# Row-wise weight sums, fold products in pairs, and a reordered opening and transition in a four-layer residual kernel

### Which function is being tuned?

```python
def modulated_linear(x, s, aff_w, aff_b, w, b):          # used twice in layer 0 (k and o)
    style = s @ aff_w.T + aff_b
    w_mod = w[None] * style[:, None, :]
    demod = rsqrt(sum(w_mod * w_mod, axis=2) + 1e-8)
    return einsum('bni,boi->bno', x, w_mod * demod[:, :, None]) + b
# layer 0: kx = modulated_linear(x, k); per token: attention of its 16 heads of 32 over
#          one another with q = k = v = kx; then modulated_linear(., o)
# layer 1: U = (cond @ W_dec + b_dec).reshape(B, 513, 30); param = U @ V (30 x 512)
#          out = x @ param[:, :-1] + param[:, -1]
# layer 2: styles = cond @ (affine_w / 16).T + affine_b
#          dcoefs = rsqrt(sum((weight * styles)**2) + 1e-8)
#          out = clip((x * styles) @ weight.T * dcoefs + bias, -256, 256)
# layer 3: six blocks (two chained layer norms with gathered rows, x plus each of three
#          condition MLPs, two more norms), weighted by softmax(aw), concatenated to 3072,
#          then silu(cat @ int_W1 + int_b1) @ int_W2 + int_b2 and a layer norm
x = x + layer0(x); x = x + layer1(x); x = x + layer2(x); x = x + layer3(x)
```

### What was edited?

The sums of squares of the three demodulations become two short steps: each of four products forms the row of sums of one 128-row block in its own 32 output rows (`row_sum`), ACT copies it, and four products with a selection matrix `pick` add the blocks and turn the row into columns (`column_sum`). The styles of the layer-0 output and of layer 2 are formed together in the same manner. R is formed in two column halves that DVE adds. The eight fold products become four steps of two batches in two half-column pairs, in two banks, at steps 29 to 32. The large MLP and output weights are loaded behind the third input tile; several small tasks of `prepare` stand in other steps; the U copy of the last round stands one step earlier. At the passage from the first part to the second, the first tile's transposition, norm and split are taken out of `refine` into `begin` and stand earlier, `low_rank(1)` on ACT and the first `x_product` on PE too, and GpSimd's first gathers stand later.

```diff
 def order(engine):
     yield "attend", T + 4
-    if engine in ("POOL", "SP"):
+    if engine == "SP":
         yield "refine", -2
     yield "split", "x"
     yield "chunk", 1
     yield "attend", T + 5
+    yield "first_end", 2                       # DVE: layer1_end(0, 2)
     yield "split", "t"
     yield "chunk", 2
     yield "chunk", 3
     yield "attend", T + 6
-    yield "lift", 1
-    if engine in ("PE", "POOL"):
-        yield "attend", T + 7
+    if engine == "POOL":
+        yield "refine", -2
+    if engine == "ACT":
+        yield "lift", 1
+    yield "begin", 0
+    if engine == "DVE":
+        yield "lift", 1
+    yield "attend", T + 7
+    if engine == "ACT":
+        yield "split", "s"
     yield "refine", -1
-    if engine not in ("PE", "POOL"):
-        yield "attend", T + 7
     if engine == "SP":
         yield "refine", 0
-    yield "split", "s"
+    if engine != "ACT":
+        yield "split", "s"
...
 # SP
-            for j, n in enumerate(MLPS):
-                sp.dma_start(mlp_w2[j][:, :, :], ...)
-            sp.dma_start(w_raw[1][:, :, :], ...)
-            sp.dma_start(table_at[0:MLP_ROWS, :], I["table_rows"])
+            sp.dma_start(aff[:, :, :], ...)          # was in step 4
...
             def prepare(s):
+                if s == 0:                           # behind the third input tile
+                    sp.dma_start(w_raw[1][:, :, :], ...)
+                    sp.dma_start(table_at[0:MLP_ROWS, :], ...)
+                    for j, n in enumerate(MLPS):
+                        sp.dma_start(mlp_w2[j][:, :, :], ...)
...
 # PE
+            def row_sum(wsq_):
+                for c in range(C):
+                    mm = nc.tensor.matmul(ps_x[LOW * c:LOW * c + LOW, :], sq_wide[:, c, :], wsq_[:, c, :], start=True, stop=True)
+                return mm
+            def column_sum():
+                for c in range(C):
+                    mm = nc.tensor.matmul(ps_first[:, c, :], row_sums[:, c * P:(c + 1) * P], pick[:, 0:B], start=True, stop=True)
+                return mm
...
-                nc.tensor.matmul(ps_x[:, :], u_t[low, c * P:(c + 1) * P], r_rows[low, :], start=True, stop=True).then_inc(a_mm, 1)
+            def fold_products(c):
...
+                for half in range(2):
+                    cols = slice(half * F // 2, (half + 1) * F // 2)
+                    for b, bank in enumerate((ps_x, ps_u)):
+                        low = slice(b * LOW, (b + 1) * LOW)
+                        mm = nc.tensor.matmul(bank[:, cols], u_t[low, c * P:(c + 1) * P], r_rows[low, cols], start=True, stop=True)
+                        if half == 1:
+                            mm.then_inc(a_mm, 1)
...
                 if s == -1:
-                    square_sums(nc, ps_squares[:, 0, :, :], w_sq[0], stsq_ko[:, 0, :, :]).then_inc(squares_step, 1)
+                    row_sum(w_sq[0]).then_inc(squares_step, 1)
+                    pe.wait_ge(consts_in, 16 * 4)
+                    pe.wait_ge(squares_step, 2)      # ACT copied the row
+                    column_sum().then_inc(squares_step, 1)
                 if s == 1:
+                    for j, weight in enumerate((affs[1], aff)):
+                        for c in range(S // P):
+                            at_row = LOW * (j * S // P + c)
+                            mm = nc.tensor.matmul(ps_x[at_row:at_row + LOW, :], cond_wide[:, c, :], weight[:, c, :], start=True, stop=True)
...
-                    for b in range(B):
-                        for c in range(S // P):
-                            mm = nc.tensor.matmul(ps_style_o[b], cond_bc[:, c, b, :], affs[1][:, c, :], ...)
-                    styles_turned(nc, ps_first[:, 1, :, :], affs[1], cond).then_inc(style_step, 1)
+                if s == 2:
+                    for b in range(B):
+                        nc.tensor.matmul(ps_style_o[b], select[:, b, :], row_sums[:, :], start=True, stop=True).then_inc(style_o_mm, 1)
+                    for c in range(C):
+                        mm = nc.tensor.matmul(ps_pairs[:, c, :, :], row_sums[:, c * P:(c + 1) * P], pick[:, B:3 * B], ...)
...
                 if s == 18:
                     for c in range(C):
-                        mm = nc.tensor.matmul(ps_x[0:B * LOW, :], v_t[:, c, :, :], raw[3][:, c, :], start=c == 0, stop=c == C - 1)
+                        half = slice(B * LOW * (c % 2), B * LOW * (c % 2 + 1))
+                        mm = nc.tensor.matmul(ps_x[half, :], v_t[:, c, :, :], raw[3][:, c, :], start=c < 2, stop=c >= 2)
...
 # ACT
+            def begin():
+                act.wait_ge(x3_ready, C)
+                act.wait_ge(a_stored[0], 16 * 2)
+                act.wait_ge(a_stored[1], 16 * 2)
+                nc.scalar.activation(hi["x3"][:, :, :], xt[0][:, :, 0:P], ACT.Copy).then_inc(hi_ready["x3"], 1)
+                act.wait_ge(k_done, T)
+                normalize(LN1, 0, xn[:, :], x3_turned)
             def refine(s, has):
+                if b == 0:
+                    low_rank(g)
...
 # DVE
-                if 26 <= s < 26 + 2 * C:
-                    fold_sum(s - 26)
-                if 27 <= s <= 30:
-                    fold_low(s - 27)
+                if FOLD_AT <= s < FOLD_AT + C:       # FOLD_AT = T - 3
+                    fold_sum(1, s - FOLD_AT)
+                if FOLD_AT < s <= FOLD_AT + C:
+                    fold_low(s - FOLD_AT - 1)
+                if FOLD_AT <= s < FOLD_AT + C:
+                    fold_sum(0, s - FOLD_AT)
+            def begin():
+                first_norm(0)
+                x3_low(0)
```

More of the change, by code:

```diff
@@ L154, in order, with run_order @@
         yield "refine", s
-def run_order(engine, attend, prepare, split, refine, lift=None, low_rank=None, chunk=None):
+def run_order(engine, attend, prepare, split, refine, lift=None, low_rank=None, chunk=None, begin=None, first_end=None):
     for kind, s in order(engine):
@@ L172, in run_order @@
             chunk(0, s)
+        elif kind == "begin" and begin:
+            begin()
+        elif kind == "first_end" and first_end:
+            first_end(0, s)
 SPLITS = ("x", "t", "s", "h", "out")
@@ L181, in body @@
     U_AT, ROUNDS = 5, -(-RANK // Q)
+    U_END = U_AT + 2 * (ROUNDS - 1)
     O_AT = 2 * G
+    FOLD_AT = T - 3
     SECOND = GROUPS // B
@@ L741, in prepare @@
                 if s == 5:
+                    pe.wait_ge(squares_step, 6)
+                    column_sum().then_inc(squares_step, 1)
+                if s == 6:
                     pe.wait_ge(mlp_step, 14)
@@ L779, in prepare @@
                 if s == 24:
+                    pe.wait_ge(raw_in[1], 16 * 2)
+                    table_product(4, 3)
                     pe.wait_ge(u_step, 10)
                     pe.wait_ge(wsq_ready, 1)
[L782 to L785, removed]
+                    pe.wait_ge(style_ready, 4)
+                    row_sum(wsq).then_inc(demod2_step, 1)
+                if s == 26:
+                    pe.wait_ge(raw_in[2], 16 * 2)
+                    table_product(5, 4)
                     pe.wait_ge(demod2_step, 2)
+                    column_sum().then_inc(demod2_step, 1)
                     for c in range(C):
@@ L841, in low_rank, with turn_x3, x_product @@
                 mm.then_inc(u_done, 1)
+            def turn_x3(b):
+                q, i = divmod(b, G)
+                pe.wait_ge(x3_ready, C * (q + 1))
+                if later(b, 2):
+                    pe.wait_ge(lo_ready["h"], b - 1)
+                else:
+                    pe.wait_ge(softmax_step, nth(SOFTMAX, "low", T))
+                for j in range(C):
+                    mm = nc.tensor.transpose(tp[0][:, j, :], xt[q % 2][:, j, i * P:(i + 1) * P], ident[:, :])
+                mm.then_inc(turned["x3"], 1)
+            def x_product(c):
+                pe.wait_ge(lo_ready["x3"], c + 1)
+                if later(c, 1):
+                    pe.wait_ge(g_ready, c)
+                else:
+                    pe.wait_ge(w_lo_ready, 1)
+                    pe.wait_ge(ol_ready, T)
+                product(ps_3, "x3", Wt["x"], last=False).then_inc(l3x_done, 1)
+            def begin():
+                turn_x3(0)
             def refine(s, has):
@@ L847, in refine @@
                     chunk(g, k - 1)
[L848 to L857, removed]
+                if has(-1) and b > 0:
+                    turn_x3(b)
                 if has(0):
@@ L873, in refine @@
                     turn(g_out, tp[2]).then_inc(turned["g"], 1)
+                if b == 0:
+                    x_product(0)
                 if has(0):
[L875 to L881, removed]
+                    if c > 0:
+                        x_product(c)
                     pe.wait_ge(s_ready, c + 1)
@@ L986, in prepare @@
             def prepare(s):
-                r, due = u_round(s - 1)
-                if due:
+                r, due = u_round(s if s == U_END else s - 1)
+                if due and s <= U_END:
                     act.wait_ge(dec_used, r + 1)
@@ L992, in prepare @@
                     else:
```

(135 more changed lines are left out.)

219 lines of the change are left out of this document (105 added, 114 removed).

### Where does the old version spend its time?

One profiled execution on the slowest core, in us unless ns is written; L12 is line 12 of the kernel. 1 busy time (PEld: TensorE's weight loads), 2 busy tenths in 40 slices (PEclk: granted clock), 3 DMA queues, 4 the chain that ended last, 5 costly groups with the idle time before them and its releaser, 6 DMA issues.

```text
span 1078.6 us, 18225 instructions
## 1 busy us (share of the span) xinstructions
PE 1021.0 (95%) x6598; PEld 799.8 (74%) x6598; DVE 666.9 (62%) x1209; ACT 486.0 (45%) x762; POOL 700.0 (65%) x636
## 2 busy tenths in 40 slices
PE   7898999999989987899999999999999999999993
PEld 5576777667767665688888887788888888888882
DVE  5577776667668656766566557656656656654441
ACT  2476877767556822533333324423333333333231
POOL 4454666566646444867777777777777777777852
PEclk9888999999989989899999999999999999999997
DMA  9254456453321444323313315214214214123210
GB/s 306 94 180 138 143 198 215 138 172 137 128 87 62 129 143 152 110 69 110 109 60 110 109 60 155 103 60 125 95 60 143 77 61 157 62 75 105 88 54 19
DMA packets 56012, 124.04 MB, mean 115 GB/s; under 512 B 7683, under 2 KB 9861, under 8 KB 54900
## 3 DMA queue, kind: packets, MB, share of 16 engines
q1 hardware_dynamic: 44148, 80.93, 22.0%
q0 software_dynamic: 11776, 41.95, 12.4%
HBM read 104.91 MB, written 17.95 MB: 114 GB/s over the span
## 4 chain that ended last, share of the span: by engine, by line
PE 77%; DVE 6%; issue 5%; POOL 4%; ACT 3%; DMA 3%; SPq 2%; POOLq 0%; DVEq 0%; ACTq 0%
PE ps L581 39%; PE ps_y L588 7%; PE ps_k L643 6%; PE ps_o L588 6%; PE tp L593 5%; PE ps_s L619 2%; PE ps_v L632 2%; PE tp L856 2%; PE ps L918 1%; DMA x_in<-in_x_turned 1%; ACT k_diag L935 1%; PE ps_vt L611 1%; PE ps_u L664 1%; PE ps_s L616 1%; PE ps_t L675 1%
## 5 line engine op out<-in xcount | busy, mean ns | idle before, releaser
L1626 POOL TENSOR_TENSOR rstd<-var_eps,half 128x1 f32<-128x1 f32 x96 | 54.3, 566 | 124.2 <-DVE var_eps L1430 123.4
L1106 ACT ACTIVATE g_out<-ps 128x512 f32<-128x512 f32 x32 | 19.1, 597 | 178.0 <-PE ps L918 178.0
L1555 POOL TENSOR_TENSOR om<-om,bc 128x512 f32<-128x512 f32 x32 | 44.1, 1377 | 81.0 <-DVE om L1247 81.0
L935 ACT ACTIVATE at_diag<-at 32x512 f32<-32x512 f32 x128 | 80.2, 626 | 9.5 <-DVE at L1221 8.4
L935 ACT ACTIVATE k_diag<-kt 32x512 f32<-32x512 f32 x128 | 80.1, 626 | 1.1
L1436 DVE TENSOR_SCALAR shift_n<-mean_var,rstd 128x1 f32<-128x1 f32 x96 | 20.5, 214 | 95.4 <-POOL rstd L1626 93.2
L1571 POOL TENSOR_TENSOR e<-e,rinv 128x512 f32<-128x512 f32 x32 | 33.6, 1051 | 62.4 <-DVE rinv L1208 62.4
L1057 ACT ACTIVATE h<-h,shift_n,rstd 128x512 f32<-128x512 f32 x32 | 26.1, 816 | 84.1 <-DVE shift_n L1436 84.1
L1416 DVE TENSOR_TENSOR t_lo<-tp,t_hi 128x512 fp32r<-128x512 f32 x64 | 43.8, 684 | 31.7 <-ACT t_hi L1053 31.7
L1567 POOL TENSOR_SCALAR xb<-xb,bias_o 128x512 f32<-128x512 f32 x32 | 52.5, 1642 | 7.7 <-DMA xb<-in_x_wide 7.7
L962 ACT ACTIVATE e<-low 128x512 f32<-128x512 f32 x32 | 20.2, 632 | 80.3 <-DVE low L1195 80.3
(11 more groups left out here) (271 smaller groups left out, 3280.3 us busy)
## 6 DMA issues: line engine op xcount, KB each, us to landing
raw<-in_dec_w SPq DMA_DIRECT2D x30, 512.0 KB, 5.3
x_in<-in_x_turned SPq DMA_DIRECT2D x32, 256.0 KB, 4.5
xb<-in_x_wide SPq DMA_DIRECT2D x32, 256.0 KB, 4.0
x_dram<-xb SPq DMA_DIRECT2D x32, 256.0 KB, 3.2
xt<-x_dram SPq DMA_DIRECT2D x8, 1024.0 KB, 8.2
out<-o SPq DMA_DIRECT2D x32, 256.0 KB, 2.0
raw<-in_int_W SPq DMA_DIRECT2D x7, 1024.0 KB, 6.6
wk_raw<-in_w_k_t SPq DMA_DIRECT2D x4, 256.0 KB, 4.2
```

The lines of the kernel that those rows point to most:

```text
L935: last = nc.scalar.activation(dst[g, :, q, :], src[g, :, :], ACT.Copy)
L1555: nc.gpsimd.tensor_tensor(om[:, :], om[:, :], bc[:, STYLE_O, t // TB, :], ALU.mult).then_inc(mix_step, 1)
L1626: nc.gpsimd.tensor_tensor(rstd[:, k:k + 1], var_eps[:, k:k + 1], half[:, :], ALU.pow).then_inc(norm_step[k], 1)
```

### What were the times without the change?

| what | value |
|---|---|
| time, median of 3 runs | 1083.62 us (1083.57 to 1085.38) |
| the profiled execution: its time, its span | 1080.62 us, 1078.6 us |
| mean granted TensorE clock of it | 0.97 |
| busy: PE, DVE, POOL, ACT | 1021.0, 666.9, 700.0, 486.0 us |
| the chain that ended last: PE, DVE, issue, POOL | 77%, 6%, 5%, 4% of the span |

### Did it help?

Faster: a run takes 2.6% less time than it did.

The changed kernel takes 1055.93 us (median of 4 runs, 1054.41 to 1058.43); the kernel before took 1084.5 us in the same comparison. The ratio is 0.9737, with a 95% interval of 0.9712 to 0.9761: 28.6 us less. The profiled execution took 1056.21 us, with a span of 1054.3 us and a mean granted clock of 0.985 (0.97 before).

The account below looks back on a forecast made before the run. TensorE was taken to bound the kernel, busy for 1021.0 of 1078.6 us. Terms of 4 + 4 + 3 + 5 + 4 + 3 + 1 + 5 = 29 us were cut to 21, from 1083.6 to 1062 us; range 1048 to 1077 us.

Parts of the forecast that it names:

- That TensorE's list bounds the first 440 us: First 440 us: what the change leaves out of TensorE's list counts almost fully, if no other engine falls behind.
- The cut for overlap: Whole sum: some of the 29 us overlaps or is met by ACT and DVE, so 21 us were counted.
- The first sum of squares: Opening, first demodulation: 6.96 us of TensorE become an estimated 3 us by row step, copy and narrow products; 4 us less.
- The other two demodulations: Second and third demodulations: the same new row and column steps save about 4 us more together.
- The earlier third tile: Opening: third input tile, on the chain for 12.09 us, is asked for ahead of the large weights; 5 us less.
- The styles: Output styles, 1.91 us per batch and 2.94 us turned, 2.92 us idle ahead: formed with layer 2's, some 3 us less.
- The wait of 3.0 us for the bias: Ahead of the first fold product: TensorE's 3.0 us wait goes, counted as 3 us.
- The fold: End of the first part: eight products at 1.05 us become four pair steps of about that length; 4 us less.
- R: The forming of R, now in two column halves that DVE adds: 1 us less.
- The transition: Passage to the second part: with z and first x product earlier, about 5 us of TensorE's 9.4 us wait go.
- GpSimd's chain of norms: Transition: it keeps the rest of TensorE's 9.4 us wait for z, beyond the about 5 us that go.
- The feared slowdown: Start of second part: fold sums crowd DVE and ACT, layer 2 waits, TensorE restarts at lower clock; about 1090 us, slower 0.07.

Follow-up runs that it names:

- run 24: Not a run label: part of the sentence "TensorE had just run 24 instructions of two columns", where run is a verb.

### Why was the prediction right in direction and too small?

**The outcome.** The kernel went from 1084.5 to 1055.9 us, 28.6 us less. The forecast was 1062 us with a range of 1048 to 1077 us, from a sum of 29 us that was cut to 21 us for overlap between engines. Direction and range hold.

**The main cause.** There are several. The largest that was isolated is the order of the loads: with the five large loads (three second MLP weights, the output weight, the table rows) put back ahead of the third input tile, and nothing else undone, the kernel took 1063.85 us, 8.2 us more (some 3 us either way), and the first four tiles took 36.3 us from tile 0's first product to tile 3's, as before the change (36.1 us), against 30.9 us with it. The second is the order of VectorE's list in step 26: with only its 2.31 us sum of two weights moved behind the bias in the kernel before, that kernel took 1077.96 us, 5.5 us less (3.6 to 7.6). With the third demodulation's sums formed by narrow products again the kernel took 3.9 us more, and with the output weight split two blocks a step, in two steps, and not one block a step in four, 2.7 us more; those two have an uncertainty of about 4 us each. The four add up to 20 of the 28.6 us, though no run shows that they add: three were measured in the changed kernel and one in the kernel before. The rest, shorter fold products, styles and R, is seen in TensorE's timeline and was not isolated by a run.

**That TensorE's list bounds the first 440 us: right.** The lead, the time by which a tile's first product starts earlier than before, was 7.4 us at tile 2, 11.0 us at tile 24 and 22.9 us at tile 31, with swings of one or two us between, and 24.7 us at the third tile of the second part; then it stayed. What was saved early was not given back.

**The cut for overlap, from 29 to 21 us, was too large, partly by chance.** It held that other engines would take back some 8 us. The measured 28.6 us are close to the uncut sum, but not because its terms came true: some did overlap as the cut foresaw, and gains that the sum left out made up for them.

- The first sum of squares was to give 4 us. In the profiled execution it gave 0.2 us: a block of the weights landed only at 8.9 us, and TensorE waited 3.44 us for VectorE's square, which stands in its list behind that block's split. In the profiled executions of the five edits of the changed kernel tile 0 started at 14.9 to 15.1 us, 1.8 to 2.0 us earlier than before. The forecast counted 3 us for the products and the copy. They took 4.6 us, as the 1.05 us that it took for the row step comes from a stretch at the upper clock level, and in the opening the same step took 1.94 us; the arrival of the weights and the squares were left out.
- The other two demodulations were to give 4 us. TensorE's own time for them fell from 7.3 us (twice 3.63) to 4.1 us (1.07, 0.95, 1.04 and 1.05), 3.2 us.
- The earlier third tile was to give 5 us; with the loads put back, 8.2 us were lost (some 3 us either way), and 4 to 7 us by the traces. Behind the wait that came back stood a stretch at the lower clock, with 0.63 us for a product in place of 0.39 us.
- The styles were to give 3 us. TensorE's own time for them fell from 8.5 us (1.91, 1.88, 2.94 and 1.84) to 4.1 us (1.07, 1.02, 1.02 and 0.95). The 2.92 us wait ahead of the turned styles, which the forecast named with them, belonged to the third tile's transfer; and with the loads put back the first four tiles took as long as before in spite of the shorter styles. So these two terms overlap.
- The wait of 3.0 us for the bias was to go. It went, and moving the sum alone in the kernel before gave 5.5 us, since the clock in the window with that wait rose from 0.80 to 1.00.
- The fold was to give 4 us. Eight products of 1.05 to 1.12 us (the first 2.07 us, at the lower clock) became four pair steps of 1.13 us, 4 to 5 us by the timeline. R was to give 1 us; its product fell from 3.65 to 1.94 us, 1.7 us.
- The transition was to give 5 us. The lead grew by 1.8 us from tile 31 to the third tile of the second part, and the early z gave nothing that can be measured: with it put back, the kernel took 1057.08 us, 1.2 us more and within the uncertainty, because the wait for z (2.4 to 3.7 us) and the one behind it for the split of t (5.5 to 3.1 us) share one sum. The forecast said that GpSimd's chain of norms keeps the rest, and the trace shows it: the split of t stands behind a norm in VectorE's list that waits for GpSimd's `rstd`, and that stands behind three gathers in GpSimd's list.
- Not in the forecast at all: the spreading of the output weight's split over four steps, 2 to 4 us at tile 7 by the traces, and the clock. The forecast took it in only as the risk of a slower restart. From 25 us to the transition the granted clock was 0.94 before and 0.98 after, by estimate up to 17 us in these two executions, part of which is already in the terms above; no run isolates it.

**The feared slowdown** from the fold at the end of the first part did not come: the lead went from 21.2 us at tile 27 to 22.9 us at tile 31, through those steps.

### What carries over to other kernels?

In a list-ordered kernel that one engine bounds, ask first what stands ahead of a waited-for item in another queue: here a load order and one 2.31 us vector instruction were worth 8.2 and 5.5 us, more than any rewritten product that was isolated. A wait of TensorE costs more than its length when the granted clock falls behind it, so add the slow stretch that the trace shows behind the wait, and take the price of a product from a row at the clock level of the place where it will stand. A wait in a chain of several engines is worth only what is left after the next wait in the same chain; moving its cause alone can measure nothing.

### What did the runs show of the hardware?

The same instructions can run at either clock level. From tile 26's first product to tile 27's, the changed kernel took 13.0 us at a granted clock of 1.00, and 15.7 us at 0.81 with only z moved back to the end of ScalarE's list, some 110 us further on. In both, TensorE had just run 24 instructions of two columns, and no wait stood between; in the second the clock then stood at the lower level for some 6 us. The clock alone is thus worth 2.7 us from one execution to the next in this stretch. No run here shows what decides between the two.

Products of two batches in different rows of the array and in different banks started 0.01 to 0.02 us apart, with the batches alternating in the list and with all of batch 0's products ahead of batch 1's. The Trainium skill, "TensorE: Matmul & The Clock Gate", section "Part 3: Packing small matmuls — row/col tiling", says that products in different row groups run at the same time; the trace agrees, with eight instructions of 0.37 to 0.48 us ending 1.13 us after the first began.

While VectorE's 2.31 us sum of two weights ran, GpSimd's addition to `om`, 1.29 us in the step before, took 3.31 us; in two edited kernels it took 3.31 and 3.32 us beside the same sum. Lines of GpSimd's and of VectorE's timeline of the changed kernel:

```profile
269.75 1.29 POOL L1647 TENSOR_TENSOR om<-om,bc 128x512 f32<-128x512 f32 x1 [2.68 <-DVE om L1319]
...
279.27 3.31 POOL L1647 TENSOR_TENSOR om<-om,bc 128x512 f32<-128x512 f32 x1 [2.71 <-DVE om L1319]
```

```profile
279.11 2.31 DVE L1453 SCALAR_TENSOR_TENSOR raw<-raw,wv 128x2048 f32<-128x2048 f32 x1
```

The Trainium skill, "SBUF — State Buffer", section "SBUF: two separate sides", says that a VectorE instruction with two SBUF inputs and a GpSimd instruction hold a shared pair of ports one after the other, each for its whole length; 3.31 us agree with 2.0 us of being held up and 1.3 us of work.
